# The first pair of x transposed ahead of the spread row, x on one queue, and a new order of the work on every engine

## The edit

Pair 0 of x is transposed before the row is spread. Pairs 1, 2 and 3 of x are loaded by SyncE's queue behind pair 0 and Wq, Wk, Wv, and the row is loaded by ScalarE's queue. Which of the K-V and Q products run on GpSimd changes, and so do the idle multiplications, the use of the PSUM banks, and the order of the calls on TensorE, VectorE, ScalarE and GpSimd from start to end. No call computes anything else than before. The table of banks and most of the order in the feed-forward part are left out here.

```diff
-    KV_PRODUCTS_ON_POOL = (1, 3, 5)
-    W_PRODUCTS_ON_POOL = (3, 5, 7)
+    KV_PRODUCTS_ON_POOL = (3, 5, 7)
+    W_PRODUCTS_ON_POOL = (3, 7)
...
     IDLE_MATMULS = {
-        ("rows", 0): 14, ("x_t", 0): 4, ("qk", 0): 2, ("x_t", 2): 3, ("token", 3): 10, ("f1", 0, 0): 4,
+        ("x_t", 0): 12, ("x_t", 1): 3, ("token", 2): 11, ("xn2_t", 0): 2, ("f1", 0, 0): 4,
     }
...
             sp.dma_start(xs[:, pair(0), :], x_v[:, pair(0), :]).then_inc(x_loaded[0], 16)
             sp.dma_start(wqkv, wqk1[:, 0:3 * E]).then_inc(wqkv_loaded, 16)
-            sp.dma_start(one_row[:, :], rows[None, :]).then_inc(rows_loaded, 16)
-            sp.dma_start(xs[:, pair(3), :], x_v[:, pair(3), :]).then_inc(x_loaded[3], 16)
+            for p in range(1, PAIRS):
+                sp.dma_start(xs[:, pair(p), :], x_v[:, pair(p), :]).then_inc(x_loaded[p], 16)
...
             constants(); masks(); scales(); rstd("in", 0); reorder("v"); rstd("in", 1); rstd("in", 2)
-            rstd("in", 3); kv_products(1); scale_w3(); kv_products(3); centre_w23(); kv_products(5); w_products(3)
-            w_products(5); token_gain(0); w_products(7); rstd("attn", 0); rstd("attn", 1); rstd("mid", 0)
-            rstd("mid", 1); tokens(2); low("gate", 0, 0); rstd("attn", 2); rstd("attn", 3); low("gate", 0, 3)
-            rstd("mid", 2); rstd("mid", 3); low("h1", 0, 1); rstd("ffn", 0); rstd("ffn", 1); low("h1", 2, 1)
-            low("gate", 3, 2); rstd("ffn", 2)
+            rstd("in", 3); scale_w3(); kv_products(3); centre_w23(); kv_products(5); kv_products(7); w_products(3)
+            w_products(7); rstd("attn", 0); rstd("attn", 1); token_squares(2); rstd("mid", 0); rstd("mid", 1)
+            token_gain(2); low("gate", 0, 0); low("gate", 0, 1); rstd("attn", 2); rstd("attn", 3); rstd("mid", 2)
+            rstd("mid", 3); low("h1", 0, 3); low("gate", 1, 1); low("h1", 1, 0); rstd("ffn", 0); low("gate", 2, 0)
+            low("gate", 2, 1); low("gate", 2, 2); low("gate", 3, 0); rstd("ffn", 1); low("gate", 3, 3)
+            rstd("ffn", 2)
...
             act.dma_start(columns_sb[:, :], columns).then_inc(columns_loaded, 16)
-            for p in (1, 2):
-                act.dma_start(xs[:, pair(p), :], x_v[:, pair(p), :]).then_inc(x_loaded[p], 16)
-            load_table(EXP_AND_LN); reorder("q"); reorder("k"); copy_rows(); copy_x_t(0); lambda_exp(); relu(0)
-            v_copy(1); exp(0); copy_x_t(1); rests(0); v_copy(3); relu(1); exp(1); relu(2); rests(1); v_copy(5)
-            exp(2); copy_x_t(3); rests(2); relu(3); exp(3); kv_copy(3); squares(0); head_ln(0); head_exp(0)
-            squares(1); token_squares(0); copy_kv_t(2); head_ln(1); token_ln(0); head_exp(1); kv_copy(5)
...
+            act.dma_start(one_row[:, :], rows[None, :]).then_inc(rows_loaded, 16)
+            load_table(EXP_AND_LN); reorder("k"); reorder("q"); copy_x_t(0); copy_rows(); lambda_exp(); relu(0); exp(0)
+            copy_x_t(1); copy_x_t(2); relu(1); v_copy(3); exp(1); rests(0); relu(2); copy_x_t(3); exp(2)
+            copy_kv_t(0); v_copy(5); v_copy(7); rests(1); relu(3); exp(3); copy_kv_t(1); rests(2); copy_kv_t(2)
+            kv_copy(3); squares(0); head_ln(0); head_exp(0); squares(1); token_squares(0); head_ln(1); head_exp(1)
+            kv_copy(7); token_squares(1); token_ln(0); token_exp(0); squares(2); token_ln(1); token_exp(1)
+            load_table(GELU_AND_TANH); squares(3); mlp_gelu(0); mlp_gelu(1); load_table(EXP_AND_LN); block_squares(0)
+            head_ln(2); block_squares(1); head_ln(3); head_exp(2); head_exp(3); mid_squares(0); token_squares(3)
+            mid_squares(1); token_ln(2); token_ln(3); token_exp(2); token_exp(3); load_table(GELU_AND_TANH); tanh(0, 0)
+            tanh(0, 1); xn2_high(1); tanh(0, 2); tanh(0, 3); mlp_gelu(2); mlp_gelu(3); tanh(1, 0)
+            high("gate", 0, 0); tanh(1, 1); high("gate", 0, 1); high("gate", 0, 2); high("gate", 0, 3)
+            block_squares(2); tanh(1, 2); block_squares(3); tanh(1, 3); gelu("h1", 0, 0); high("h1", 0, 0)
...
-            stats_in(0); stats_in(1); scale_in(0); stats_in(2); stats_in(3); lambda_products(); scale_in(1)
-            lambda_fold(); scale_in(2); elu(0); copy_x_t(2); kv_products(0); scale_in(3); elu(1); kv_products(2)
-            copy_kv_t(0); w23_sums(); elu(2); w_products(0); copy_kv_t(1); w_products(1); kv_products(4)
-            w_products(2); elu(3); gain_columns(); kv_products(6); heads(0); kv_products(7); heads(1)
-            w_products(4); flag(); token_gain(1); tokens(0); tokens(1); w_products(6); heads(2); block_residual(0)
-            block_residual(1); heads(3); token_squares(3); normalise_mid(0); token_gain(2); xn2_high(0); xn2_low(0)
-            token_gain(3); normalise_mid(1); tokens(3); silu(0, 0); silu(0, 1); gate(0, 0); silu(0, 2); gate(0, 1)
...
+            stats_in(0); scale_in(0); stats_in(1); stats_in(2); stats_in(3); lambda_products(); scale_in(1)
+            scale_in(2); elu(0); kv_products(0); kv_products(1); scale_in(3); elu(1); lambda_fold(); w23_sums()
+            kv_products(2); elu(2); w_products(0); kv_products(4); elu(3); w_products(1); kv_products(6)
+            w_products(2); w_products(4); w_products(5); gain_columns(); heads(0); copy_kv_t(3); heads(1)
+            w_products(6); flag(); token_gain(0); tokens(0); token_gain(1); tokens(1); block_residual(0); heads(2)
+            heads(3); block_residual(1); normalise_mid(0); xn2_high(0); xn2_low(0); normalise_mid(1); token_gain(3)
+            tokens(2); tokens(3); silu(0, 0); silu(0, 1); xn2_low(1); silu(0, 2); silu(0, 3); gate(0, 0)
+            gate(0, 1); gate(0, 2); gate(0, 3); silu(1, 0); silu(1, 1); low("gate", 0, 2); low("gate", 0, 3)
+            silu(1, 2); silu(1, 3); block_residual(2); low("h1", 0, 0); block_residual(3); gate(1, 0)
+            low("h1", 0, 1); high("gate", 1, 0); normalise_mid(2); low("gate", 1, 0); low("h1", 0, 2); gate(1, 1)
...
-            spread_rows(); transpose_x(0); qk(0); v(0); transpose_x(1); transpose_x(2); v(1); qk(1); qk(2)
-            kv_transposes(0); kv_transposes(1); transpose_x(3); v(2); kv_transposes(2); kv_fold(0)
-            kv_transposes(3); qk(3); v(3); kv_fold(1); w_transposes(0); w_transposes(1); kv_transposes(4)
-            head_sums(0); w_transposes(2); w_transposes(3); kv_transposes(5); head_sums(1); token_sums(0)
-            kv_fold(2); kv_transposes(6); kv_transposes(7); token_sums(1); total_rests(); w_transposes(4)
-            kv_fold(3); w_transposes(5); mlp_up(0); mlp_up(1); head_sums(2); mlp_down(0); w_transposes(6)
-            w_transposes(7); mlp_down(1); head_sums(3)
+            transpose_x(0); spread_rows(); qk(0); v(0); transpose_x(1); transpose_x(2); qk(1); v(1); qk(2)
+            kv_transposes(0); transpose_x(3); kv_transposes(1); v(2); v(3); qk(3); kv_fold(0); kv_transposes(2)
+            kv_transposes(3); w_transposes(0); kv_transposes(4); kv_transposes(5); kv_fold(1); w_transposes(1)
+            kv_fold(2); kv_transposes(6); w_transposes(2); head_sums(0); w_transposes(3); kv_transposes(7)
+            head_sums(1); w_transposes(4); kv_fold(3); token_sums(0); w_transposes(5); token_sums(1); total_rests()
+            w_transposes(6); w_transposes(7); mlp_up(0); mlp_up(1)
 
             def with_ffn(exact):
-                token_sums(2); token_sums(3); transpose_xn2(0); up("f1", 0, 0, exact); up("f1", 0, 1, exact)
-                up("f1", 0, 2, exact); up("f2", 0, 0, exact); up("f2", 0, 1, exact); up("f2", 0, 2, exact)
-                up("f1", 0, 3, exact); mlp_up(2); transpose_xn2(1); mlp_up(3); up("f2", 0, 3, exact); mlp_down(2)
...
+                head_sums(2); mlp_down(0); mlp_down(1); head_sums(3); token_sums(2); token_sums(3)
+                transpose_xn2(0); up("f1", 0, 0, exact); up("f1", 0, 1, exact); up("f1", 0, 2, exact)
+                up("f1", 0, 3, exact); transpose_xn2(1); up("f2", 0, 0, exact); mlp_up(2); mlp_up(3)
+                up("f2", 0, 1, exact); up("f2", 0, 2, exact); up("f1", 1, 0, exact); up("f1", 1, 1, exact)
+                up("f1", 1, 2, exact); up("f1", 1, 3, exact); up("f2", 0, 3, exact); mlp_down(2); mlp_down(3)
+                hidden("h1", 0, 0, 0, 4, exact); hidden("h1", 0, 1, 0, 4, exact); hidden("h1", 0, 2, 0, 1, exact)
+                hidden("h1", 0, 3, 0, 1, exact); up("f2", 1, 0, exact); hidden("h1", 0, 2, 1, 4, exact)
...
```

More of the change, by code:

```diff
@@ L39, in layer_program @@
     BANK_USES = [
[L40 to L43, removed]
[6 rows of a table removed]
[L50 to L53, removed]
[5 rows of a table removed]
+        [("x_t", 0), ("qk", 2), ("kv", 1), ("kv", 3), ("block", 0), ("f1", 0, 1), ("f2", 0, 2), ("h1", 0, 0),
+         ("h2", 0, 0), ("y", 0), ("h1", 3, 2), ("h2", 3, 2)],
+        [("rows", 0), ("kv_t", 0), ("attn", 0), ("rests", 0), ("block", 1), ("xn2_t", 1), ("f1", 1, 0),
[7 rows of a table added]
+        [("x_t", 1), ("x_t", 3), ("kv_t", 1), ("kv_t", 3), ("attn", 3), ("f1", 0, 3), ("f2", 0, 3), ("h1", 0, 1),
[5 rows of a table added]
```

(84 more changed lines are left out.)

47 lines of the change are left out of this document (removed), and 23 rows, old and new, of the table BANK_USES.

## What the kernel has to compute

```python
x = x + layernorm(attn(layernorm(x)))
x = x + layernorm(ffn(layernorm(x)))

def attn(x):                                   # 16 heads of 8, linear attention within a token
    xn = rms(x, g1)
    Q, K, V = xn @ Wq.T, xn @ Wk.T, xn @ Wv.T
    pQ, pK = elu(Q), elu(K)
    # outer products of K and V, summed over the heads, applied to Q
    w1, w2 = pQ1 @ (pK1 * V) * SCALE, pQ2 @ (pK2 * V) * SCALE
    a = (1 - LAMBDA_INIT) * rms(w1 - lmb * w2, g2)
    a = rms(a, g3) + a
    return gelu(a @ W1.T) @ W2.T + a

def ffn(x):                                    # 128 -> 512 -> 512 -> 512 -> 128, ternary weights
    h = silu(x @ w1.T * s1) * (x @ w2.T * s2)
    h = gelu(h @ h1.T * sh1)
    h = gelu(h @ h2.T * sh2)
    return h @ w3.T * s3
```

## Baseline

| what | before |
|---|---|
| time, median of 3 runs | 98.92 us (98.78 to 98.99) |
| time of the profiled execution | 99.15 us |
| span of the profiled execution, slowest core | 97.4 us (cores: 96.7 to 97.4) |
| granted TensorE clock, by core | 0.990 to 1.000 |
| PE busy | 90.3 us (93%) x714 |
| DVE busy | 61.9 us (64%) x166 |
| ACT busy | 65.5 us (67%) x181 |
| POOL busy | 37.7 us (39%) x67 |
| HBM read, written | 3.75 MB, 0.52 MB |

### Its profile

How to read it: one execution, slowest core, us unless ns; L and a number is a source line. 1 busy time by engine, 2 the same in 40 slices (tenths; PEclk the granted TensorE clock), 3 DMA queues, 4 the chain that set the end, 5 groups by cost and what they waited for, 6 DMA issues and landing times.

```text
span 97.4 us, 2053 instructions; the slowest of 8 cores (96.7 to 97.4 us)
## 1 busy us (share of the span) xinstructions
PE 90.3 (93%) x714; PEld 86.5 (89%) x714; DVE 61.9 (64%) x166; ACT 65.5 (67%) x181; POOL 37.7 (39%) x67
## 2 busy tenths in 40 slices
PE   3999899699999999899999999999999999999940
PEld 3997789699999899698899999999999999999930
DVE  0339469999994550398889986406899659380040
ACT  0421498985368899979998995826666863573970
POOL 6858339789503664463079430000005431200030
PEclk9999999999999999999999999999999999999998
DMA  1889999992000000000000000000000110000003
GB/s 43 247 176 226 253 334 389 437 417 98 0 3 3 7 3 0 0 0 0 0 7 0 0 0 7 0 0 0 0 0 0 60 55 0 7 0 7 0 7 108
DMA packets 4030, 7.05 MB, mean 72 GB/s; under 512 B 433, under 2 KB 2482, under 8 KB 3762
## 3 DMA queue, kind: packets, MB, share of 16 engines
q1 hardware_dynamic: 3442, 6.56, 20.5%
q10 hardware_dynamic: 576, 0.34, 1.2%
HBM read 3.75 MB, written 0.52 MB: 44 GB/s over the span
## 4 chain that ended last, share of the span: by engine, by line
PE 81%; DVE 7%; ACT 4%; issue 3%; POOLq 1%; POOL 1%; DVEq 0%; ACTq 0%
PE ps L1018 15%; PE ps L1020 15%; PE ps L885 13%; PE ps L873 10%; PE ps L999 8%; PE ps L1033 4%; DVE prods L321 2%; PE ps L945 2%; PE ps L901 2%; PE ps L969 2%; PE ps L980 2%; PE ps L979 2%; PE ps L939 2%; PE ps L926 2%; ACT L517 1%
## 5 line engine op out<-in xcount | busy, mean ns | idle before, releaser
L658 ACT ACTIVATE h_act<-ps,columns_sb 128x256 f32<-128x256 f32 x32 | 14.0, 474 | 8.2 <-PE ps L1020 8.1
L885 PE MATMUL ps<-ident,prods 128*128 128x128 f32 x128 | 15.6, 274 | 0.8 <-DVE prods L321 0.8
L1018 PE MATMUL ps<-h_act_hi,h_hi 128*128 128x256 f32 x64 | 16.0, 285 | 0.0
L1018 PE MATMUL ps<-gate_act_hi,h_hi 128*128 128x256 f32 x64 | 15.7, 282 | 0.0
L1020 PE MATMUL ps<-h_act_lo,h_hi 128*128 128x256 f32 x64 | 15.6, 280 | 0.0
L1020 PE MATMUL ps<-gate_act_lo,h_hi 128*128 128x256 f32 x64 | 15.5, 279 | 0.0
L885 PEld LDWEIGHTS ps<-ident,prods 128*128 128x128 f32 x128 | 14.3, 143 | 1.2 <-issue 1.0
L873 PE MATMUL ps<-ident 128*128 128x128 f32 x74 | 12.4, 334 | 1.6 <-POOL ident L418 1.6
L873 PEld LDWEIGHTS ps<-ident 128*128 128x128 f32 x74 | 11.7, 244 | 2.0 <-POOL ident L418 1.6
L1018 PEld LDWEIGHTS ps<-h_act_hi,h_hi 128*128 128x128 f32 x64 | 12.0, 188 | 0.1
L1020 PEld LDWEIGHTS ps<-gate_act_lo,h_hi 128*128 128x128 f32 x64 | 12.1, 188 | 0.0
(11 more groups left out here) (126 smaller groups left out, 197.7 us busy)
## 6 DMA issues: line engine op xcount, KB each, us to landing
h_full<-in_h_t SPq DMA_DIRECT2D x2, 1024.0 KB, 12.7
h_hi<-h_full SPq DMA_DIRECT2D x2, 1024.0 KB, 6.3
f_full<-in_f_t SPq DMA_DIRECT2D x1, 512.0 KB, 8.2
f_hi<-f_full SPq DMA_DIRECT2D x1, 512.0 KB, 7.8
out<-x SPq DMA_DIRECT2D x3, 128.0 KB, 1.8
w_sb<-in_w SPq DMA_DIRECT2D x1, 320.0 KB, 6.9
xs<-in_x SPq DMA_DIRECT2D x2, 128.0 KB, 3.8
xs<-in_x ACTq DMA_DIRECT2D x2, 128.0 KB, 5.2
```

Of the source, the lines that this page charges most:

```text
L658: nc.scalar.activation(act_full[name][:, p % 2, j, :], bank(name, p, j)[:, 0:PTOK], ACT.Gelu, scale=scale[:, j:j + 1]).then_inc(full_ready ...
L885: last = nc.tensor.matmul(to, source[:, b * PT:(b + 1) * PT], ident[:, :], is_transpose=True, start=(b == 0), stop=(b == blocks - 1))
L1018: nc.tensor.matmul(to, w_hi[what][:, w_at], act_hi[source][:, p % 2, k, :], start=(k == 0), stop=False)
```

## On the chip

Faster: a run takes 0.52% less time than it did.

| what | before | after |
|---|---|---|
| time, median of 7 runs | 98.99 us (98.78 to 99.12) | 98.49 us (98.22 to 98.64) |
| ratio after to before | | 0.9948, 95% interval 0.9932 to 0.9965 |
| span of the profiled execution, slowest core | 97.4 us | 96.6 us (cores: 96.0 to 96.6) |
| first product with Wq and Wk starts, slowest core | 10.59 us | 7.74 us |
| first product with Wq and Wk starts, median core | 10.05 us | 7.8 us |

A forecast was written before the change was run, and what follows sets the result against it. The prediction took TensorE to bound the kernel. From 98.92 us it took off 1.3 us for the earlier feed-forward start and added 0.3 us for a new wait, giving 97.9 us, with a range of 96.6 to 99.3 us.

The forecast's parts named there:

- TensorE's useful work is the same: Whole kernel: TensorE's useful work is unchanged, so the time falls by its earlier start, less new waits.
- The first product starts 2.3 us earlier: Kernel start: the first product with Wq and Wk starts near 8.3 us instead of 10.59, about 2.3 us earlier.
- TensorE reaches mlp_down 1.3 us earlier: Before the feed-forward part: TensorE reaches mlp_down about 1.3 us earlier, having left other work for behind it.
- The chain of small norms keeps its length, 8.4 us: From pair 0's last mlp_down tile to the feed-forward part: 8.4 us, unchanged, so that part starts about 1.3 us earlier.
- A new wait of 0.3 us in the feed-forward part: Feed-forward part: the new order asks for pair 0's four gate blocks sooner, with a new wait of about 0.3 us.
- The strongest way to the other side: VectorE's longer list delays norms, no earlier feed-forward start; new-order waits add 0.7 us: 99.6 us; slower by over 0.2%: 0.23.

## Afterwards

### Why the prediction had the right sign and twice the size

The prediction said 97.9 us, faster by 1.0 us in its sum; the kernel went from 98.99 to 98.49 us, 0.50 us faster (ratio 0.9948, 0.9932 to 0.9965). The time lies inside the range of 96.6 to 99.3 us. The main cause: the change gains 2.85 us at its start (2.2 us on the median core), and the new order behind it spends most of that. VectorE's `lambda_fold`, four short operations that make a small matrix, now stands where GpSimd runs a product of 1.96 us beside it, and one of its operations takes 1.78 us instead of 0.24. With that fold alone moved back to its early place, the kernel took 97.49 us.

The account, by the time at which the feed-forward part starts on the median core: 44.5 us before; 46.1 with the new order and the old start; 43.85 with both; 42.5 with both and the fold early. So the start is worth 2.2 us and arrives whole, the order costs 1.6 us, and about 1.35 us of these are the place of the fold.

- **TensorE's useful work is the same, so only an earlier start or fewer waits count.** Right. From the start of the feed-forward part to the end of the span both kernels take 52.4 us.
- **The first product starts 2.3 us earlier.** Right in mechanism: 10.59 to 7.74 us, 2.85, on the slowest core, and 2.2 on the median core. The estimate put the end of the 24 idle instructions at 7.4 us. By the row that it used, 28 in 6.34 us from 1.58 on, it should have said 7.0, and they ended at 6.6, having taken 5.04 us. With the old start put back into the changed kernel the time was 100.55 us, so the start is worth about 2 us there.
- **TensorE reaches mlp_down 1.3 us earlier.** This step failed. Pair 0's mlp_down, the last product of its small MLP, comes later, at 37.27 instead of 36.59 us. Two things explain it. The new order puts the w_transposes of tiles 6 and 7, 1.9 us of TensorE's time, ahead of the small MLP instead of behind; the prediction had them the other way round. Less these 1.9 us TensorE is 1.2 us ahead there, near the 1.3 that was forecast. And VectorE's product of K and V of tile 2 started at 17.67 us, as late as before (17.72), though the elu ahead of it was 2.74 us earlier; TensorE waited 1.1 us for it. The prediction looked at the number of products on VectorE and not at what stands between them.
- **The chain of small norms keeps its length, 8.4 us.** This failed too, to the good: 37.27 to 44.16 us, 6.9. The same w_transposes stood inside it in before. That these two misses, 2.0 us to the bad and 1.5 us to the good, nearly make each other up is luck, and so is a total as near as this one. The squares of the last pair are out of the chain's way on ScalarE as well. In before ScalarE squares the residual from 40.56 us on, 0.7 us after VectorE has written it at 39.86; in after at 40.07, 0.03 us after 40.04. Counted from ScalarE's second table load, which is free of mlp_down's own place (36.09 us before, 36.34 after), the chain is 8.87 us before and 7.82 after, and 7.83 with the old start put back, so this gain of 1.0 us comes from the new order and not from the start.
- **A new wait of 0.3 us in the feed-forward part.** It didn't come: 52.4 us on both sides. The spans of the two profiled executions differ by 0.8 us, as the starts of the feed-forward part do; the medians of the times differ by 0.5, as one of these executions lies 0.16 us above its median and the other 0.14 below.
- **The strongest way to the other side: VectorE's longer list holds up the norms.** Near to what happened in kind, as the head start was used up on VectorE; but by the place of a small operation, not by the extra product.

Neither part of the change gains alone. The new order with the old start is 1.4% slower than before. The new start alone, in the old order, is not faster: its ratio is 1.0057 (1.0012 to 1.0101), and its executions in which every core's mean granted clock was 0.991 or more took 98.87 to 99.17 us, as before does. Yet its median core starts the feed-forward part at 43.3 us, earlier than in the whole change, and its last core at 44.9. In it ScalarE comes to the call that reads the first feed-forward weights before they have landed, and pair 1 waits behind it: 2.48 us on the slowest core, 1.02 on the fastest. With that call moved behind the exponential, pair 1 was on time on all cores (second elu at 14.5 to 15.0 us), but the next such call waited 1.48 us and the kernel took 99.09 us. In the whole change both calls stand behind more of the first pairs' work, neither waits for weights on any core of its profiled execution, and the cores start the feed-forward part within 0.6 us of each other.

That GpSimd's product holds the fold up is shown by its end (17.02 us, GpSimd's at 16.99) and by taking the overlap away (0.25 us). The Trainium skill, "SBUF — State Buffer", section "SBUF: two separate sides", gives a mechanism for it: VectorE and GpSimd share a pair of ports by an exclusive lock and do not split its bandwidth. Whichever starts first has the pair for its whole instruction, and the other is blocked; on VectorE's side this concerns operations in a mode that uses two ports, or with two inputs in SBUF while GpSimd's reads SBUF too. The traces agree with that: the operation of 0.24 us ends just behind GpSimd's of 1.96 us, and with the product of tile 2 moved ahead of the fold it was the fold's first operation, with two inputs in SBUF, that ended at 16.41 us just behind GpSimd's 16.38. Which mode VectorE used no trace shows.

What stays open: how much of the 0.5 us is owed to the queues alone (with the old queues the ratio was 0.9974, 0.9937 to 1.0011), what the remaining quarter of a microsecond of the order's cost was spent on, and what lowered the clock in the slower executions of the new start alone.

### What to carry to other kernels

A head start at the front is worth what the next engine in the line passes on: put the start and the order back one at a time, follow the lead engine by engine, and compare the starts of the same operation in both traces until the lead drops. A short VectorE operation that lies in time over a long GpSimd one can cost the long one's duration, so small constants are made before GpSimd's products begin. When work moves forward in time, look for calls in the same lists that wait for transfers: they were hidden by the old delay, and the core whose weights land last can then set the time.
